# Splitting the factors of a state-space convolution kernel by channels, and reordering the work ahead of its first convolution

### What is the reference?

```python
# L0: causal convolution of each channel with its own response, then D, then a mask by length
dtA = (-exp(log_A_real) + 1j * A_imag) * exp(log_dt)[:, None]          # (32, 64)
Ct  = (C[..., 0] + 1j * C[..., 1]) * (exp(dtA) - 1) / A
K   = 2 * einsum('hn,hnl->hl', Ct, exp(dtA[:, :, None] * arange(512))).real
x = x + (causal_conv(x, K) + x * D[:, None]) * (arange(512) < length[:, None])
# L1: a gate for each channel from the masked mean over time and a 5-tap convolution over channels
y = einsum('bet,bt->be', x, mask2) / length2
x = x + x * sigmoid(conv1d(y, conv_w))[:, :, None]
# L2: weight (512 x 512) plus lora, quantised to a codebook of 64, times x over time
delta = lora_B @ lora_A * 0.5
idx   = searchsorted(thresholds, ((weight + delta) / exp(scale_log)), side='left')
x = x + x @ (cb[idx] * exp(scale_log) + delta).T
# L3: a 32 x 32 channel matrix for each sequence, picked out of 16
x = x + einsum('bct,bcd->bdt', x, weights[condition])
```

### What was edited?

- The factors (phases, sines, magnitudes, products) of channels 0-7 are made first on VectorE and ScalarE; those of channels 8-31 after them, with calls of their own.
- TensorE transposes all of x, makes the first response, and only then the four lora products. The second and third responses follow the first convolution pair, the product that spreads the thresholds follows the second.
- lora_A and lora_B are loaded on the sync queue behind x and no longer on ScalarE's; the zero pad is stored by ScalarE's queue; the weight is loaded behind the first three `hank` sources.
- The lowest code is written over `quant` by ScalarE in two halves, between turns, and no longer by GpSimd; the codes' comparisons start three pairs later, and the first overlays come behind the first merge. GpSimd makes the length masks before it gathers the channel matrices.

```diff
--- before
+++ after
...
+            sp.dma_start(la[:, :], lora_A).then_inc(S["in_la"], 16)
             for k, lengths in enumerate((len_conv, len_gate)):
                 sp.dma_start(leni[:, k, :], bass.AP(lengths.tensor, 0, [[0, P], [1, B]])).then_inc(S["in_len"], 16)
             sp.dma_start(cwt[:, :], bass.AP(conv_w.tensor, 0, [[0, P], [1, TAPS]])).then_inc(S["in_cw"], 16)
-            sp.wait_ge(S["consts"], 1)
-            sp.dma_start(kpad[:, L:PAD], zpad[:, :]).then_inc(S["pad_written"], 16)
             sp.wait_ge(S["pad_written"], 16)
             for i in range(NPAIR):
...
+                if i == NSLOT - 1:
+                    sp.dma_start(w_in[:, :, :], weight.rearrange("(t p) i -> p t i", p=P)).then_inc(S["in_w"], 16)
                 if i == 6:
...
             g.tensor_scalar(d_one[:, :], dcol[:, :], 1.0, None, ALU.add).then_inc(S["d_one_ready"], 1)
-            pool.wait_ge(S["init"], 1)
-            g.tensor_copy(quant[:, :, :].rearrange("p t (g k) -> p (t g) k", k=P), scodes[:, 0, :].unsqueeze(2).to_broadcast([P, 16, P])
-                          ).then_inc(S["init"], 1)
-            pool.wait_ge(in_x[NG - 1], 16)
-            pool.wait_ge(S["in_cond"], 16)
-            g.indirect_dma_start(wsel[:, :], None, cond_W.rearrange("k c d -> k (c d)"),
-                                 bass.IndirectOffsetOnAxis(ap=condi[:, 0:1].bitcast(U32), axis=0)).then_inc(S["sel_in"], 16)
+            pool.wait_ge(S["kfac"], 2)
             pool.wait_ge(S["in_len"], 32)
...
@@ -313,6 +304,11 @@
                 g.tensor_scalar(keep[:, c, :], lenf[:, 0, :], pcol[:, 0:1], float(P * c), ALU.subtract, ALU.is_gt)
                 last = g.tensor_scalar(mask2[:, c, :], lenf[:, 1, :], pcol[:, 0:1], float(P * c), ALU.subtract, ALU.is_gt)
             last.then_inc(S["masks"], 1)
+            pool.wait_ge(S["in_cond"], 16)
+            g.indirect_dma_start(wsel[:, :], None, cond_W.rearrange("k c d -> k (c d)"),
+                                 bass.IndirectOffsetOnAxis(ap=condi[:, 0:1].bitcast(U32), axis=0)).then_inc(S["sel_in"], 16)
...
             act.dma_start(dcol[:, :], D.rearrange("(o h) -> o h", o=1)).then_inc(S["in_d"], 16)
             act.dma_start(cin[0:H, :, :], C).then_inc(S["in_c"], 16)
-            act.dma_start(lb[:, :, :], lora_B.rearrange("(t p) r -> p t r", p=P)).then_inc(S["in_lb"], 16)
-            act.dma_start(la[:, :], lora_A).then_inc(S["in_la"], 16)
             act.wait_ge(S["consts"], 1)
+            act.dma_start(kpad[:, L:PAD], zpad[:, :]).then_inc(S["pad_written"], 16)
             a.activation(warm[:, :], quarter_rad[:, :], ACT.Tanh).then_inc(S["warm"], 1)
...
+            def sines_of_blocks(k):
+                h0, h1 = FACTOR_PARTS[k]
+                act.wait_ge(S["sinU_in"], k + 1)
+                a.activation(fU[:, 0, h0:h1, :], fU[:, 1, h0:h1, :], ACT.Abs).then_inc(S["abs_done"], 1)
+                a.activation(sU[:, 1, h0:h1, :], fU[:, 1, h0:h1, :], ACT.Sin, scale=-TWO_PI).then_inc(S["sin_done"], 1)
+                act.wait_ge(S["abs_done"], k + 1)
+                a.activation(sU[:, 0, h0:h1, :], fU[:, 0, h0:h1, :], ACT.Sin, bias=quarter_rad[:, 0:1], scale=-TWO_PI).then_inc(S["sin_done"], 1)
+            def sines_within(k):
+                h0, h1 = FACTOR_PARTS[k]
+                act.wait_ge(S["sinV_in"], k + 1)
+                a.activation(sV[:, h0:h1, :], fV[:, h0:h1, :], ACT.Sin, bias=phase_rad[:, 0:1], scale=-TWO_PI).then_inc(S["sin_done"], 1)
...
             square(1)
             square(2)
             x_evac(4)
-            act.wait_ge(S["sinU_in"], 1)
-            a.activation(fU[:, 0, :, :], fU[:, 1, :, :], ACT.Abs).then_inc(S["abs_done"], 1)
             square(3)
-            act.wait_ge(S["abs_done"], 1)
-            a.activation(sU[:, 0, :, :], fU[:, 0, :, :], ACT.Sin, bias=quarter_rad[:, 0:1], scale=-TWO_PI).then_inc(S["sin_done"], 1)
             square(4)
-            a.activation(sU[:, 1, :, :], fU[:, 1, :, :], ACT.Sin, scale=-TWO_PI).then_inc(S["sin_done"], 1)
+            x_evac(5)
             square(5)
-            x_evac(5)
+            square(6)
+            sines_of_blocks(0)
+            square(7)
+            x_evac(6)
+            sines_within(0)
+            for g in range(7, NG):
+                x_evac(g)
             act.wait_ge(S["lbT_done"], 1)
             a.mul(lbT[:, :], psX[0][0:R, :], 0.5).then_inc(S["lbT_sb"], 1)
-            square(6)
-            x_evac(6)
-            square(7)
-            x_evac(7)
-            act.wait_ge(S["sinV_in"], 1)
-            for h0, h1 in FACTOR_PARTS:
-                a.activation(sV[:, h0:h1, :], fV[:, h0:h1, :], ACT.Sin, bias=phase_rad[:, 0:1], scale=-TWO_PI).then_inc(S["sin_done"], 1)
-            x_evac(8)
+            kernels_out(0)
             delta_evac(0)
-            x_evac(9)
+            sines_of_blocks(1)
             delta_evac(1)
-            x_evac(10)
-            x_evac(11)
             delta_evac(2)
-            x_evac(12)
+            sines_within(1)
             delta_evac(3)
-            x_evac(13)
-            x_evac(14)
-            x_evac(15)
-            for k in range(len(K_PARTS)):
-                kernels_out(k)
+            def lowest_code(t0, t1):
+                act.wait_ge(S["scodes_ready"], 1)
+                a.copy(quant[:, t0:t1, :].rearrange("p t (g k) -> p (t g) k", k=P),
+                       scodes[:, 0, 4 * t0:4 * t1].unsqueeze(2).to_broadcast([P, 4 * (t1 - t0), P])).then_inc(S["init"], 1)
             def upper(i):
...
-                if i < 2 * FAST_SLOTS:
-                    beyond(i // 2, 2 * (i % 2))
-                    beyond(i // 2, 2 * (i % 2) + 1)
+                if 1 <= i < len(K_PARTS):
+                    kernels_out(i)
+                if i == 0:
+                    lowest_code(0, 2)
+                if i == 2:
+                    lowest_code(2, 4)
+                if FIRST_CODES <= i < FIRST_CODES + 2 * FAST_SLOTS:
+                    j, t = divmod(i - FIRST_CODES, 2)
+                    beyond(j, 2 * t)
+                    beyond(j, 2 * t + 1)
                 if i >= UPPER_LAG:
                     upper(i - UPPER_LAG)
...
+            def block_product(k):
+                h0, h1 = FACTOR_PARTS[k]
+                par_step(v.tensor_tensor, tU[:, h0:h1, :], tw[:, h0:h1].unsqueeze(2).to_broadcast([P, h1 - h0, AS]),
+                         ramp[:, 0:AS].unsqueeze(1).to_broadcast([P, h1 - h0, AS]), ALU.mult)
...
+            def double(step, mag, k, of, part):
+                w, (h0, h1) = 1 << k, FACTOR_PARTS[part]
+                dve.wait_ge(S["pow_chain"], of + 1)
+                step(v.tensor_tensor, mag[:, h0:h1, w:2 * w], mag[:, h0:h1, 0:w],
+                     pows[of][:, h0:h1].unsqueeze(2).to_broadcast([P, h1 - h0, w]), ALU.mult)
+            def factors(k):
+                h0, h1 = FACTOR_PARTS[k]
+                hs = slice(h0, h1)
+                al = par[:, 0, hs].unsqueeze(2).to_broadcast([P, h1 - h0, AS])
+                be = par[:, 1, hs].unsqueeze(2).to_broadcast([P, h1 - h0, AS])
+                dve.wait_ge(S["par_chain"], n["par_chain"])
+                dve.wait_ge(S["sin_done"], 3 * k + 2)
...
+            block_product(0)
...
             dve.wait_ge(S["trig_done"], 3)
             dve.wait_ge(S["params"], 2)
             coef_step(v.scalar_tensor_tensor, pm[:, 12, :], q, 2.0, ep, ALU.mult, ALU.mult)
-            par_step(v.tensor_scalar, fU[:, 1, :, :], tU[:, :, :], ROUND, None, ALU.add)
+            within_product(0)
+            block_turns(0)
             v.tensor_tensor(pm[:, 15, :], ep, pm[:, 5, :], ALU.mult)
             coef_step(v.tensor_tensor, pm[:, 14, :], em, pm[:, 12, :], ALU.subtract)
-            dve.wait_ge(S["par_chain"], n["par_chain"])
-            v.scalar_tensor_tensor(fU[:, 1, :, :], fU[:, 1, :, :], ROUND, tU[:, :, :], ALU.subtract, ALU.subtract).then_inc(S["sinU_in"], 1)
+            block_phase(0)
+            within_turns(0)
             coefs_so_far()
             v.tensor_tensor(aE, E, two(aa), ALU.mult)
             coef_step(v.tensor_tensor, bE, E, two(bb), ALU.mult)
-            par_step(v.tensor_tensor, tV[:, :, :], tau.unsqueeze(2).to_broadcast([P, H, RS]),
-                     ramp[:, 0:RS].unsqueeze(1).to_broadcast([P, H, RS]), ALU.mult)
+            within_phase(0)
             coefs_so_far()
             v.tensor_tensor(pm[:, 20, :], pm[:, 19, :], pm[:, 16, :], ALU.subtract)
             coef_step(v.tensor_tensor, pm[:, 21, :], pm[:, 18, :], pm[:, 17, :], ALU.add)
-            par_step(v.tensor_scalar, fV[:, :, :], tV[:, :, :], phase[:, 0:1], ROUND, ALU.add, ALU.add)
+            double(magV_step, magV, 0, 0, 0)
             coef_step(v.tensor_tensor, G, G, two(inv), ALU.mult)
-            dve.wait_ge(S["par_chain"], n["par_chain"])
...
+            double(magV_step, magV, 1, 1, 0)
...
-            double(magV_step, magV, 0, 0)
-            thr_step(v.tensor_reduce, cnt, act_row[:, 0:NTH], AX_X, ALU.add)
+            double(magV_step, magV, 2, 2, 0)
```

(169 more changed lines are left out.)

### Where does the old version spend its time?

One profiled execution on the slowest core, in us unless ns is written; L12 is line 12 of the kernel. 1 busy time (PEld: TensorE's weight loads), 2 busy tenths in 40 slices (PEclk: granted clock), 3 DMA queues, 4 the chain that ended last, 5 costly groups with the idle time before them and its releaser, 6 DMA issues.

```text
span 145.1 us, 2111 instructions
## 1 busy us (share of the span) xinstructions
PE 128.1 (88%) x705; PEld 107.7 (74%) x705; DVE 104.3 (72%) x247; ACT 70.9 (49%) x124; POOL 34.1 (23%) x49
## 2 busy tenths in 40 slices
PE   0369879996299999999999899999999999999991
PEld 0346725485199999999999788888888888888891
DVE  5899993699866888785555899959655555573351
ACT  0467797363499997597896430052211111111131
POOL 7150089200800000999454420000000000000000
PEclk9999995569857999999999999999999999999999
DMA  1899952001998968795400000000121211133313
GB/s 16 263 333 388 388 176 72 0 5 36 294 288 262 298 198 215 237 315 194 151 0 0 2 0 5 0 0 0 57 88 72 77 72 72 72 145 145 145 72 145
DMA packets 14379, 19.22 MB, mean 132 GB/s; under 512 B 5410, under 2 KB 5474, under 8 KB 14370
## 3 DMA queue, kind: packets, MB, share of 16 engines
q1 hardware_dynamic: 12416, 18.49, 37.9%
q10 hardware_dynamic: 1874, 0.35, 1.4%
q0 software_dynamic: 80, 0.26, 0.5%
HBM read 14.56 MB, written 4.54 MB: 132 GB/s over the span
## 4 chain that ended last, share of the span: by engine, by line
PE 80%; DVE 7%; DMA 6%; ACT 3%; issue 1%; SPq 1%
PE psC L1027 28%; PE psC L1039 10%; PE psC L1042 10%; PE psC L1047 10%; PE psC L944 4%; PE psX L937 4%; DMA hank<-kpad 2%; DMA cb<-in_condB_codebook_dram 2%; DVE tp L520 2%; DVE pm L520 2%; PE psX L1063 1%; PE psX L1061 1%; PE psX L1060 1%; DMA kpad<-ksb 1%; DVE ex L520 1%
## 5 line engine op out<-in xcount | busy, mean ns | idle before, releaser
L1027 PE MATMUL psC<-xT,toep 128*128 128x256 f32 (+1 forms) x248 | 41.0, 329 | 3.6 <-ACT toep L472 3.6
L1027 PEld LDWEIGHTS psC<-xT,toep 128*128 128x128 f32 x248 | 38.8, 203 | 5.7 <-issue 3.8
L501 ACT ACTIVATE y_hi<-psC,gate 128x512 fp32r<-128x512 f32 (+1 forms) x16 | 10.3, 662 | 31.8 <-PE psC L1047 12.1
L906 DVE SCALAR_TENSOR_TENSOR y_lo<-psC,gate,y_hi 128x512 fp32r<-128x512 f32 (+1 forms) x16 | 11.5, 716 | 18.2 <-ACT y_hi L501 18.2
L1039 PE MATMUL psC<-mt_hi,x_hi 128*128 128x512 f32 (+1 forms) x64 | 21.8, 382 | 0.7 <-ACT x_hi L441 0.7
L1042 PE MATMUL psC<-mt_lo,x_hi 128*128 128x512 f32 (+1 forms) x64 | 21.9, 381 | 0.0
L944 PE MATMUL psC<-ident,xrows 128*128 128x128 f32 x64 | 15.2, 416 | 7.2 <-DMA xrows<-in_x_dram 7.2
L944 PEld LDWEIGHTS psC<-ident,xrows 128*128 128x128 f32 x64 | 12.3, 218 | 11.0 <-issue 9.1
L778 DVE COPY_PREDICATED xT<-keep,psC 128x512 f32<-128x512 int32 x15 | 10.9, 727 | 9.3 <-PE psC L1027 9.3
L476 ACT COPY toep<-hank 128x1024 f32<-128x1024 f32 x15 | 15.6, 1040 | 3.2 <-PE psC L1027 2.3
L1047 PE MATMUL psC<-mt_hi,x_lo 128*128 128x512 f32 (+1 forms) x64 | 16.1, 378 | 0.0
(11 more groups left out here) (218 smaller groups left out, 176.9 us busy)
## 6 DMA issues: line engine op xcount, KB each, us to landing
hank<-kpad SPq DMA_DIRECT2D x15, 512.0 KB, 4.8
xrows<-in_x_dram SPq DMA_DIRECT2D x16, 256.0 KB, 5.9
out_dram<-osb SPq DMA_DIRECT2D x8, 256.0 KB, 2.1
out_dram<-quant SPq DMA_DIRECT2D x8, 256.0 KB, 2.0
w_in<-in_L_cond_weight_dram SPq DMA_DIRECT2D x1, 1024.0 KB, 8.1
hank<-kpad SPq DMA_DIRECT2D x2, 256.0 KB, 3.7
wsel_dram<-wsel SPq DMA_DIRECT2D x1, 256.0 KB, 4.6
wrows<-wsel_dram SPq DMA_DIRECT2D x4, 64.0 KB, 3.6
```

The lines of the kernel that those rows point to most:

```text
L501: a.activation(y_hi[:, g % 4, part], y_bank(g, step)[:, part], ACT.Copy, scale=gate[:, g:g + 1]).then_inc(S["y_hi_sb"], 1)
L906: v.scalar_tensor_tensor(y_lo[:, g % 4, part], y_bank(g, step)[:, part], gate[:, g:g + 1], y_hi[:, g % 4, part].bitcast(F32), ALU.mult, AL ...
L1027: last = m.matmul(conv_bank(i, j)[:, o:o + n], toep[:, i % NSLOT, j, d * P:(d + 1) * P], xh[:, 0:n // GB, :], start=(d == 0), stop=(d == N ...
```

### What were the times without the change?

| | before |
|---|---|
| time, median of 3 runs | 149.24 us (147.57 to 150.99) |
| the profiled execution's own time | 147.62 us |
| its span in the trace | 145.1 us |
| TensorE matmul busy | 128.1 us, 88% of the span |
| VectorE busy | 104.3 us, 72% |
| ScalarE busy | 70.9 us, 49% |
| GpSimd busy | 34.1 us, 23% |
| copy of an x group out of PSUM (L356) | 577 ns each |
| overlay of a quarter of the codes (L800) | 744 ns each |
| merge of a pair (L778) | 727 ns each |

### What did the forecast say?

It took the way to the first convolution as the bound, with TensorE nearly always busy afterwards: 6.6 us earlier, less 2.6 and 0.5 us, plus some 1 us back, gives 4.5 us, so 144.7 us, range 141.0 to 148.0.

### Did it help?

Faster: a run takes 5.7% less time than it did.

The changed kernel takes 140.56 us (median of 4 runs, 139.84 to 142.70) against 149.48 us before: ratio 0.9427, 95% interval 0.9303 to 0.9551. Executions of one kernel scatter, so medians here are of all of its runs, while ratios compare only the fast ones, those within 1.5% of the kernel's fastest. The traced execution of the kernel before was a short one (147.62 us, span 145.1 us), that of the changed kernel a middling one (140.72 us, span 138.6 us), so the traces show 6.5 us of the 8.9 us.

The account below looks back on a forecast made before the run.

Parts of the forecast that it names:

- the lora products out at 6 us: TensorE ahead of the first convolution: four lora products leave the way, the last two 2.07 us each, some 6 us in all.
- the last x transpose end at 23 us: TensorE ahead of the first response: the last x transpose near 23 us, paced by ScalarE's copies of 0.57 us.
- the response, put near 24.5 us: First impulse response on TensorE: ends near 24.5 us instead of 32.8 us.
- Narrower phase work: VectorE's phase work ahead of the first response: eight channels instead of all save about 3 us.
- coefficients near 18 us: VectorE's chain: the parameters are ready near 18 us, the factors near 21.5 us.
- delayed the start by 1.5 us: ScalarE ahead of the first turn: lora copies and 24 channels' sines move the convolution start from 31 to 32.5 us.
- 6.6 us earlier: Start of the first convolution: 32.5 us instead of 39.13 us.
- 2.6 us return: Between convolutions: second and third responses (0.57 and 1.11 us plus their last rows) and slot product cost 2.6 us.
- 0.5 us lost to late sources or merges: Convolution stage: 0.5 us added for a later source or late merge, VectorE having 2.2 us per 2.35 us pair.
- 1 us regained from fewer idle stretches: Last term of the sum: some 1 us comes back from fewer idle stretches.
- The other side: Convolution stage: late factors, second store, source five and merges stall 7 us, giving 151.5 us; chance of slower 0.08.

### Why was the prediction right in direction and half the size?

**Main cause.** Before, TensorE's queue held the first response back to 31.95 us (the response is the product of the factors of the first eight channels, and the convolution waits for it): four lora products stood ahead of it, and from 21.6 us on all of it ran at 1.2 GHz. Moving the lora products behind the first response takes them off this way, and shortens the low clock there (10.3 us of it before, 3.4 us with lora moved alone, none in the full change). Made alone in the kernel before it gave 140.59 us, the time of the full change (140.56 us); taken out of the full change it cost 7.2 us (147.74 us). Most of it is the clock: nine useless products put where TensorE waited 1.6 us for ScalarE's lora copy, the order untouched, gave 141.60 us against 149.28 us. In the traces the way from the first lora product to the first response fell from 12.8 us to 8.1 us by them.

**TensorE ahead of the first response.** The prediction took the lora products out at 6 us, and let the last x transpose end at 23 us. It read the low clock in the rows (2.07 us a product) and treated it as given. With lora away the last transpose ended at 19.3 us and the response, put near 24.5 us, was copied out at 20.78 us. This is the step that failed: the saving on the way to the first response was mis-sized, 8.3 us where the traces show 12.0 us (copy of the response at 32.76 and at 20.78 us). The low clock comes with the order: it set in after TensorE had waited from 17.5 to 19.1 us for the lora copy, and stayed away up to the first response when that wait was filled. It does not come every time: with only the lowest code moved to ScalarE, the kernel before kept full clock on this way in one run of four (140.25 us).

**VectorE's chain.** Narrower phase work was to save 3 us, coefficients near 18 us. They came at 16.1 us instead of 20.8 us: about 2.85 us by the narrower work, as said, and 1.85 us because GpSimd's copy no longer blocks a VectorE instruction. The prediction had not seen that, though that instruction stood in the chain of waits before with 1.80 us. With the copy back on GpSimd in the changed kernel the response came 1.74 us later. The Trainium skill, page "SBUF — State Buffer", section "SBUF: two separate sides", has it that a GpSimd instruction that reads SBUF and a VectorE instruction with two SBUF inputs take a shared port pair whole, one after the other; the trace agrees, 1.88 us beside a copy of 1.89 us.

**ScalarE ahead of the first pair.** The prediction delayed the start by 1.5 us, because ScalarE had the lora copies and the 24 channels' sines ahead of rearranging the first source. They were done by 26.5 us; the source landed at 28.1 us, and that is what ended last. Against it the store of the response took 3.2 us instead of 1.55 us. Why stays open; the same store took 1.54 us when the changed kernel had its lowest code back on GpSimd, so the change as such does not explain it. Start: predicted 6.6 us earlier, measured 10.25 us.

**What comes back.** The prediction let 2.6 us return for the second and third responses and the slot product, which now stand between the pairs; they took 2.07 and 0.42 us. For the rest it put 0.5 us lost to late sources or merges and 1 us regained from fewer idle stretches. The first eleven pairs themselves took 29.78 us before and 29.95 us after, because the first ones ran at half clock in both, so nothing was regained; and the wait of the product with the weight for the last copy of x rose from 0.72 to 1.83 us. Together 3.76 us came back where 2.1 us was forecast.

**The sum.** Forecast 4.5 us: 6.6 earlier, 2.1 back. In the traces 6.5 us: 10.25 earlier, 3.76 back. The medians differ by 8.9 us; the other 2.4 us is in no trace, as the traced run of the kernel before was one of its short ones.

**What the other parts are worth.** With lora moved alone the convolution starts 4.8 us later than in the full change and the kernel is as fast. Its quantised weight is complete earlier. The final step of the codes on VectorE, first with lora moved alone, then in the full change (timeline of VectorE):

```profile
49.33 2.50 DVE L827 TENSOR_TENSOR quant<-quant,dlt 128x512 f32<-128x512 f32 x4 [0.56 <-issue]
```

```profile
56.68 2.50 DVE L896 TENSOR_TENSOR quant<-quant,dlt 128x512 f32<-128x512 f32 x4 [0.56 <-issue]
```

The full change loads the weight behind three sources (VectorE waits 4.3 us for it, until 34.6 us), makes the slot product after the second pair and starts the comparisons three pairs later. GpSimd's masking waits for the codes and starts at 59.3 us (51.9 us with lora moved alone), and VectorE then has the means and the last merges together: in the chain of waits they alternate to the end of the stage. The head start of the split was spent there. The full change with the factors made in one part again took 147.30 us, 6.7 us more than lora moved alone. So the other moves cost about as much as the split earns, and the two cancel. Which of those moves costs most was not tried one by one.

**The other side.** The way to a slower kernel was 7 us of stalls by late sources and merges, on top of what the responses take. It was of the right kind: late codes and merges ended the stage. It came to 1.3 us (3.76 less 2.49 us).

### What carries over to other kernels?

- A stretch with TensorE busy and the granted clock at half is not a price to be taken as given: look for a stretch ahead of it in which TensorE waits. Moving the instruction that waits, or filling the wait with useless products, can be worth more than shortening the work; here 2.2 us of filler saved 7.7 us by the medians.
- Try the parts of a change alone. Here one move gave all of the gain, and the others cancelled each other.
- When a stage gets a head start, ask which side chain must keep up with it. Here the codes of the weight came 1 us later than in the kernel before, while the convolutions began 10 us earlier.
- Look for a tiny instruction with a long time in the chain of waits: here it was a collision with another engine.

### What did the runs show of the hardware?

- The granted clock fell to half at 21.6 us, after TensorE had waited 1.6 us for ScalarE and been busy 2.4 us of the 4 us from 16 us on (before), and stayed at full when that wait was filled with products. The same order of work could also keep full clock without filler: the kernel before with the code on ScalarE did in its run of 140.25 us, behind a wait of 2.3 us, and was at 146 to 149.6 us in the others, with lower mean clocks. What decides it from run to run no trace shows. The times spread accordingly: 147.3 to 151.1 us before, 139.97 to 141.00 us in the four runs with lora moved alone.
- Ahead of the first pair TensorE waited 3.60 us for it before, 3.06 us after and 2.90 us with filler, and in all three the first pairs ran at half clock. With lora moved alone it waited 1.34 us, and they ran at full clock.
- The Trainium skill, page "TensorE: Matmul & The Clock Gate", section "Why this matters for your kernels", advises against idle gaps between bursts of products, since they bring the half clock back. The runs agree in kind, with the waits given above, except for the run of 140.25 us, whose clock stayed up behind its wait of 2.3 us.
- A VectorE instruction on 128 x 2 elements took 1.88 us beside a GpSimd copy, 0.14 us otherwise.
